# Drawing the filling's course through all of TensorE's work, and loading three input tiles before the factors

## What was changed

In `make_fill`, `own` holds attention's passes of each stretch (one pass of 512 columns for a step's scores, one and a half for the products with V of the stretch before). They are added to the needs that the course is drawn through, and to the running amount. While a group is half done, at most one N or B group may now go beside it. On SyncE's queue, x tiles 4, 5 and 6 and the second half of bv come ahead of the two factor loads, and the simulated landing times are set anew.

```diff
+    width = [1 - trim(c, mt) / 512 for c, p, mt in STEPS]
+    own = [sum(width[2 * j:2 * j + 2]) + (1.5 * sum(width[2 * j - 2:2 * j]) if j else 0.0) for j in range(n)]
+    past = 0.0
     for j in range(1, n + 1):
-        need[j] = max(need[j], need[j - 1])
+        past += own[j - 1]
+        need[j] = max(need[j] + past, need[j - 1])
...
     for j in range(n):
         part = []
+        acc += own[j]
         while lab or queue:
             if lab is None:
-                lab, k = choose(j), 0
+                lab, k, beside = choose(j), 0, 0
...
-        for x in [x for x in queue if x[0] in "NB" and ready(x, j)]:
-
+        for x in [x for x in queue if x[0] in "NB" and ready(x, j)][:1 - beside if lab else None]:
+
+            beside = 1
...
-            task("dma", ("dma", "x", n), 7.5 + 1.4 * n if n < 4 else (34.0, 36.0, 44.0)[n - 4] if n < 7 else 5.0, n >= 7 and ("A", n - 3))
+            task("dma", ("dma", "x", n), 7.5 + 1.4 * n if n < 4 else (37.0, 39.0, 46.0)[n - 4] if n < 7 else 5.0, n >= 7 and ("A", n - 3))
...
-    for name, us in (("wka", 20.0), ("wqa", 27.0), ("wva", 39.0), ("wkb", 47.0), ("wqb", 54.0), ("wvb", 61.0), ("g", 33.0)):
+    for name, us in (("wka", 18.5), ("wqa", 26.0), ("wva", 35.0), ("wkb", 43.0), ("wqb", 50.0), ("wvb", 58.0), ("g", 58.0)):
...
             s.wait_ge(s_w["wq_a"], 16)
-            s.dma_start(out=g1s[:, :].rearrange("p (t n) -> p t n", t=4),
-                        in_=dg1.rearrange("(t p) n -> p t n", p=128)).then_inc(s_g, 16)
-            s.dma_start(out=g2s[:, :].rearrange("p (t n) -> p t n", t=4),
-                        in_=dg2.rearrange("(t p) n -> p t n", p=128)).then_inc(s_g, 16)
             load_x(4)
             load_x(5)
             s.wait_ge(s_w["wv_a"], 16)
             load_x(6)
             load_bv(1)
+            s.dma_start(out=g1s[:, :].rearrange("p (t n) -> p t n", t=4),
+                        in_=dg1.rearrange("(t p) n -> p t n", p=128)).then_inc(s_g, 16)
+            s.dma_start(out=g2s[:, :].rearrange("p (t n) -> p t n", t=4),
+                        in_=dg2.rearrange("(t p) n -> p t n", p=128)).then_inc(s_g, 16)
```

## The program it belongs to

```python
# per core: x is 2048 x 1024 (float32), 16 heads of 64
h = layernorm(x)
Q, K, V = h @ Wq + bq, h @ Wk + bk, h @ Wv + bv
scores = Q @ K.T / sqrt(64) + decay_mask      # causal; -0.25 * log(i - j)
x = x + (softmax(scores) @ V) @ Wo + bo
h = layernorm(x)                              # halves: real, imaginary
W_real, W_imag = unfold(G1_R, G2_R), unfold(G1_I, G2_I)   # 512 x 512, sums of four products
x = x + [hr @ W_real.T - hi @ W_imag.T, hr @ W_imag.T + hi @ W_real.T]
```

## The kernel as it stood

| what | before |
|---|---|
| median time, 3 runs | 615.36 us |
| profiled execution: time / span of its slowest core | 614.41 / 612.8 us |
| TensorE, VectorE, ScalarE busy | 532.2, 475.3, 370.3 us |
| granted TensorE clock, 20 to 40 us, 40 to 60 us, 60 to 80 us | 1.00, 0.57, 1.00 |
| VectorE busy, 40 to 60 us, 60 to 80 us, 80 to 100 us | 11.87, 17.69, 18.50 us of 20 |
| g1 and g2, issue to landing | 11.9, 15.6 us |

### Its profile

The page is one execution under the profiler, slowest core; times in us unless marked ns, Lnnn a source line. Parts: engine busy times, 40 slices in busy tenths (PEclk is TensorE's granted clock), DMA queues, the critical chain, the costliest instruction groups (busy, mean ns, idle before and its releaser), DMA issues.

```text
span 612.8 us, 16752 instructions; the slowest of 8 cores (607.5 to 612.8 us)
## 1 busy us (share of the span) xinstructions
PE 532.2 (87%) x6144; PEld 244.1 (40%) x6144; DVE 475.3 (78%) x840; ACT 370.3 (60%) x508; POOL 36.1 (6%) x44
## 2 busy tenths in 40 slices
PE   1747987979989898999989998889999999999987
PEld 1312333434344344344434444343444444444443
DVE  5417898999999999776777677858788888878682
ACT  2610653557756677675766766747777777777220
POOL 5000000000000000000000020010111110111120
PEclk9985998999999999997999999979999999999999
DMA  8999303100012001002000019773566566656755
GB/s 185 164 203 215 61 2 104 36 2 1 3 41 66 2 3 35 3 2 71 1 3 1 2 18 154 149 132 104 136 141 140 123 139 156 139 128 151 172 103 172
DMA packets 20655, 53.03 MB, mean 87 GB/s; under 512 B 1760, under 2 KB 8928, under 8 KB 20576
## 3 DMA queue, kind: packets, MB, share of 16 engines
q0 software_dynamic: 11888, 25.17, 26.0%
q1 hardware_dynamic: 8688, 26.79, 13.5%
HBM read 51.95 MB, written 8.39 MB: 98 GB/s over the span
## 4 chain that ended last, share of the span: by engine, by line
PE 57%; DVE 14%; DMA 10%; issue 10%; ACT 7%; DVEq 0%; ACTq 0%; SPq 0%; POOL 0%; POOLq 0%
PE gp L991 11%; PE pv L1079 10%; PE stP L1055 9%; PE gp L1031 8%; PE gp L1041 7%; PE gp L1001 5%; ACT PT L931 5%; PE pr L1085 4%; DMA Wq<-wq 4%; DMA Wo<-wo 3%; DMA xrot<-x 3%; DVE PT L798 3%; DVE attnT L815 2%; PE gp L979 1%; DVE stat L660 1%
## 5 line engine op out<-in xcount | busy, mean ns | idle before, releaser
L931 ACT ACTIVATE PT<-stP,negc 128x1024 bf16<-128x1024 f32 (+1 forms) x320 | 301.4, 983 | 141.3 <-PE stP L1057 141.0
L798 DVE TENSOR_TENSOR PT<-PT,decay 128x1024 bf16<-128x1024 bf16 (+1 forms) x320 | 192.0, 606 | 49.2 <-ACT PT L931 47.2
L1079 PE MATMUL pv<-PT,V 128*32 128x256 bf16 (+3 forms) x2560 | 108.3, 262 | 4.7 <-DVE PT L798 3.9
L1055 PE MATMUL stP<-QT,KT 64*128 64x512 bf16 (+1 forms) x320 | 91.0, 354 | 8.5 <-ACT PT L931 8.2
L1057 PE MATMUL stP<-QT,KT 64*128 64x512 bf16 (+1 forms) x320 | 91.4, 355 | 0.0
L1085 PE MATMUL pr<-PT,ones 128*32 128x256 bf16 (+3 forms) x1280 | 84.2, 260 | 0.0
L1001 PE MATMUL gp<-Wv,xnT 128*128 128x512 bf16 x256 | 69.5, 404 | 15.2 <-DVE V L705 8.4
L1079 PEld LDWEIGHTS pv<-PT,V 128*32 128x32 bf16 x2560 | 53.0, 96 | 66.5 <-issue 63.2
L991 PE MATMUL gp<-xnT,Wk 128*128 128x512 bf16 x256 | 67.2, 395 | 4.4 <-DVE xnT L696 1.9
L991 PE MATMUL gp<-xnT,Wq 128*128 128x512 bf16 x256 | 63.8, 380 | 6.1 <-DVE KT L710 4.7
L1031 PE MATMUL gp<-Wo,attnT 128*128 128x512 bf16 x256 | 62.4, 380 | 5.5 <-DVE x L727 2.6
(11 more groups left out here) (67 smaller groups left out, 452.4 us busy)
## 6 DMA issues: line engine op xcount, KB each, us to landing
xrot<-x SPq DMA_DIRECT2D x24, 512.0 KB, 4.8
x<-bfn POOLq DMA_DIRECT2D x16, 512.0 KB, 5.8
out<-outb SPq DMA_DIRECT2D x16, 512.0 KB, 4.0
xrot<-bo POOLq DMA_DIRECT2D x12, 512.0 KB, 5.7
xfirst<-x SPq DMA_DIRECT2D x4, 512.0 KB, 7.1
Wk<-wk POOLq DMA_DIRECT2D x2, 1024.0 KB, 25.8
Wq<-wq POOLq DMA_DIRECT2D x2, 1024.0 KB, 36.1
Wv<-wv POOLq DMA_DIRECT2D x2, 1024.0 KB, 41.7
```

The costliest lines, as they stand in the source:

```text
L798: v.tensor_mul(pt, pt, decay[:, off + no:off + 512].unsqueeze(1).to_broadcast([128, 2, 512 - no])).then_inc(s_pm, 1)
L931: a.activation(p_tile(g, no), st_tile(g, no), AF.Exp, bias=negc[:, c * 8 + p % 2 * 4 + p // 2:][:, 0:1]).then_inc(s_exp, 1)
L1055: t.matmul(stP[g % 2][:, no:512], KT[0:64, ks:ks + 128], QT[0:64, qs + no:qs + 512], start=True, stop=True, tile_position=(0, 0))
L1079: t.matmul(pv[x:x + 32, half * 256 + no // 2:(half + 1) * 256], V[:, vo + h * 64 + half * 32:vo + h * 64 + half * 32 + 32], p_part(g, h, a ...
```

## Measured

About level: a run takes 0.46% less time than it did.

| | before | with the change |
|---|---|---|
| median time | 614.86 us (19 runs) | 612.35 us (19 runs) |
| ratio | | 0.9954, 95% interval 0.9941 to 0.9968 |
| spans of the eight cores, profiled execution | 607.5 to 612.8 us | 601.3 to 612.0 us |

The change is faster, by 2.8 us (0.0046 x 615; the interval is 2.0 to 3.6 us), where 6.5 us (615.36 - 608.9) were forecast. One of the 19 executions of each kernel took 2 to 4% longer than the others (627.82 and 639.78 us, the second with one die at a lower clock); the ratio leaves both out.

A forecast was written before the change was run, and what follows sets the result against it. Bounds: transfers and VectorE's order until the first scores, VectorE and TensorE to some 260 us, then TensorE. Loads 6 us (8 to 10 less 3 to 4) plus course 0.5 us gave 608.9 us, range 604.0 to 613.5.

The forecast's parts named there:

- the term forecast at 6 us: Start of the kernel: moving the factor loads back gains 8 to 10 us at the first scores, 3 to 4 given back.
- the one forecast at 0.5 us: Filling: its new course mostly moves passes between full and trimmed steps; 0.5 us, either way up to 2 us.
- TensorE's wait of 9.01 us: After the Q groups, from 37.43 us: TensorE waits for VectorE's squares, held behind a W step; removing this gains 6 to 9 us.
- what VectorE takes back: Up to 260 us: W steps, some 3 us, move into a nearly full VectorE; 3 to 4 us of the gain given back.
- TensorE is full anyway: Attention's stretches: TensorE is busy 36.28 to 38.63 us of 40, so moving the filling is worth only 0.5 us.

## Afterwards

### Why the prediction was wrong: the gain came from the filling's course, and the loads alone cost time

The forecast was 608.9 us: 8 to 10 us gained by the loads at the first scores, 3 to 4 us of it given back by 260 us, and 0.5 us from the new course. Measured was 0.9954 of the time before, 2.8 us. The direction was right by luck, and so was a time, 612.35 us, that lies inside the stated range of 604.0 to 613.5: the term forecast at 6 us was a loss, and the one forecast at 0.5 us carried the gain. **The new course alone took 0.9923 of the time before, some 4.7 us less; the loads alone took 1.0051, 3.1 us more.** The measured gain is what the second leaves of the first; their sum, 1.6 us, and the measured 2.8 us agree within the intervals. Below, the exponentials are the 320 of attention on ScalarE, counted from 0, and the lead is how much sooner one starts than in the kernel before (medians over the eight cores of one execution each).

**Right: the factors were what held up the start.** The forecast read TensorE's wait of 9.01 us as VectorE's order, with the squares behind a W step whose factors had not landed. The timeline of VectorE before shows that W step and its wait; right behind it stand the squares:

```profile
44.82 0.69 DVE L755 TENSOR_TENSOR wacc<-g1s,g2s 128x512 f32<-128x512 f32 x1 [10.87 <-DMA g2s<-g2t]
```

(g2 was issued at 29.12 us and landed at 44.7; the forecast took the next issue, at 29.9, for it.) With the factors moved back the wait is gone: TensorE takes the squares at 38.02 us and starts V at 39.23 us, as forecast, and at the full clock (1.89 us for 8 passes, 3.59 before). The first scores come at 48.79 instead of 63.43 us. That is 14.6 us, more than the 8 to 10 forecast.

**Wrong: this lead was carried on without asking what the next group needs.** The first scores were taken for the end of the start. Behind the first two score steps comes a Q group that needs the second half of Wq, and in the changed kernel's fixed orders of VectorE and ScalarE the first product with the decay stands behind the statistics of input tile 7, the third exponential behind those of tile 8. In the changed kernel that Q group waits 9.37 us for its weight, until 60.54 us, and then runs at half speed (3.57 us, where 8 passes take 1.89); tile 7 needs 19.81 us from its issue, where the simulation counts 5.0. The tiles' wait is the one that ends last. On the slowest core the scores of the third step, the end of tile 8's statistics on ScalarE (L869) and the exponential (L938) come in this order:

```profile
65.64 0.28 PE L1062 MATMUL stP<-QT,KT 64*128 64x256 bf16 x1
67.99 0.20 ACT L869 ACTIVATE stat<-stat 128x1 f32<-128x1 f32 x1
68.09 0.67 ACT L938 ACTIVATE PT<-stP,negc 128x512 bf16<-128x512 f32 x1
```

It is so on all eight cores: the scores were done at 64.7 us (median), the exponential came at 66.7 us. At the third exponential the lead of 15.6 us is 3.6 us. The DMA share was full in both kernels to 60 us (1.07 before and 1.09 after in 40 to 60 us). The change reordered what lands, and did not bring its end forward: the last weight half landed at 67.5 us before and at 67.2 us after (medians). With the factors kept out of SyncE's queue until the second half of Wq had landed, and the W steps free of the date told below, the kernel took 0.9814 of the time before (604.03 us). Its third exponential came 3.7 us sooner than with that date alone removed, right behind its scores, and all 3.7 us arrived at the last exponential. The Trainium skill's page "Trainium Kernel Development and Optimization", section Key Constraints, says that transfers issued from the queues of SyncE, ScalarE and GpSimd run on the same 16 engines and interleave; the trace agrees: tile 7, 512 KB on SyncE's queue, took 19.81 us behind the 0.75 MB of factors and beside the weights on GpSimd's queue, 10.3 us beside the weights with the factors out of its way, and such a tile 4.8 us in the median over the kernel.

**Wrong in size and place: what VectorE takes back.** The forecast gave 3 to 4 us for W steps spread into a full VectorE. Those steps have a date, though: the factors lie in memory that the third chunk's first normalisation writes. Before, all 56 W steps stood ahead of the product of step 87 in VectorE's program; with the change 14 of them stand behind that of step 91, the last three right ahead of the normalisation. The windows of the running sum's instructions (32 of the 56 steps touch it; stretch, length, VectorE, ScalarE, clock, DMA share, GB/s) show it, the kernel before:

```profile
180.00:260.00 80.00, 6.17 (x9) 3.42 (x6) 0.98 0.07 22
260.00:280.00 20.00, 0.00 (x0) 0.00 (x0) 1.00 0.01 2
```

the changed kernel:

```profile
180.00:260.00 80.00, 10.93 (x16) 4.59 (x8) 0.98 0.07 22
260.00:280.00 20.00, 0.68 (x1) 1.15 (x2) 0.91 0.00 1
```

and the changed kernel with the factors in the place of V's last tiles, which takes the date away, and a W step counted longer in the simulation, which spreads them wider:

```profile
180.00:260.00 80.00, 6.17 (x9) 2.28 (x4) 1.00 0.07 22
260.00:420.00 160.00, 6.17 (x9) 3.42 (x6) 0.98 0.28 58
```

The timeline of VectorE in the changed kernel at this place; L762 and L766 are W steps, L822 is the normalisation:

```profile
256.40 0.68 DVE L762 TENSOR_TENSOR wtmp<-g1s,g2s 128x512 f32<-128x512 f32 x1
...
258.08 0.68 DVE L766 TENSOR_TENSOR wacc<-wacc,wtmp 128x512 f32<-128x512 f32 x1
...
259.88 0.68 DVE L762 TENSOR_TENSOR wtmp<-g1s,g2s 128x512 f32<-128x512 f32 x1
...
261.13 0.68 DVE L766 TENSOR_TENSOR wacc<-wacc,wtmp 128x512 f32<-128x512 f32 x1
...
263.61 1.38 DVE L822 TENSOR_TENSOR attnT<-pv,recip 64x512 bf16<-64x512 f32 x2
```

and that of TensorE:

```profile
265.14 0.40 PE L1086 MATMUL pv<-PT,V 128*32 128x256 bf16 x8 [4.01 <-DVE attnT L822]
```

VectorE has no gap worth naming in these 9 us, W steps among its other work, and TensorE stands 4.01 us until the normalisation sets pv free; on the other cores it is 4.0 us too. From exponential 108 to 116 the changed kernel loses 8.3 us of its lead. The way from one to the other took 12.9 us on every core before, and 19.6 to 21.3 us with the change. With the factors in V's place, so that the W steps may run on into the fourth chunk, it took 14.7 us on every core, and 1.8 us of lead are lost. The loads alone lose 4.5 us there, and with the factors in V's place 0.3 us; their time falls from 1.0051 to 0.9974 of the kernel before. So the W steps crowded before their date are what turned the loads into a loss; how much is the date and how much the wider spread was not tried apart.

**Wrong: "TensorE is full anyway", so the new course is worth 0.5 us, up to 2.** The windows of 40 us that this rested on say 91 to 97% busy, and cannot show gaps of 1 us or where the clock falls. What the course moves is small: the first stretch of a pair of heads, in which the products with V are still the narrow ones of the pair before, gets up to 2.5 passes more (28 of the 32 get more), and most last stretches and some full ones get less. The windows around exponential 120 (stretch, length, TensorE, weight loads, VectorE, ScalarE, GpSimd, clock, DMA share, GB/s), core 0 before, where it starts at 272.1 us:

```profile
270.00:279.00 9.00, 6.45 (x89) 3.23 (x87) 7.64 (x15) 6.27 (x9) 0.00 (x0) 1.00 0.00 0
279.00:286.00 7.00, 6.78 (x68) 3.51 (x70) 3.68 (x7) 2.38 (x3) 0.00 (x0) 0.51 0.25 77
```

the two rows of TensorE's timeline there that begin after a gap of over 1 us:

```profile
274.31 0.81 PE L1001 MATMUL gp<-Wv,xnT 128*128 128x512 bf16 x3 [1.27 <-DVE xnT L696]
278.16 0.33 PE L979 MATMUL gp<-ident_s,xnrot 128*128 128x128 bf16 x3 [1.21 <-DVE V L705]
```

and core 5 with the course alone, where it starts at 271.5 us:

```profile
270.00:279.00 9.00, 7.76 (x120) 4.54 (x118) 7.51 (x15) 6.68 (x11) 0.00 (x0) 1.00 0.19 60
279.00:286.00 7.00, 6.40 (x80) 2.90 (x77) 5.00 (x8) 4.62 (x6) 0.00 (x0) 1.00 0.25 77
```

Before, gaps of 1.27 us (at 273.0) and 1.21 us (at 277.0) come close on one another and the granted clock falls to the half level for the next 7 us; with the new course the second gap is missing and the clock stays. Before, both gaps are there on all eight cores, but the clock falls behind them on six only, for 3.4 or 6.8 us; with the new course the second gap is missing and the clock stays on all eight. So the gaps go before the fall here, and do not always bring it. The page "TensorE: Matmul & The Clock Gate" of the Trainium skill, in Part 1, names two states that one will see, 1.2 and 2.4 GHz, and says that the clock goes by how busy TensorE has been recently; the trace agrees on the two levels (granted 0.5 and 1.00 here). Summed from exponential 32 to the last, mean of the eight cores:

| kernel | length, us | TensorE without a matmul, us | at half the clock, us |
|---|---|---|---|
| before | 429.2 | 32.5 | 12.8 |
| course alone | 423.7 | 29.8 | 4.7 |
| course mirrored | 435.9 | 39.3 | 12.4 |

Of the 5.5 us that the course alone gains here, 2.7 are gaps, and 8.1 us less at half the clock are worth 4 at most, since half of such a time is lost; the two together are 6.7, so not all of it counts. With the course mirrored (attention's passes counted with the opposite sign) 6.7 us were lost here, and the gaps alone grew by 6.8. That time and gaps follow the course is shown by the two signs, 0.9923 and 1.0143 of the time before. The half clock did not follow it both ways: mirrored, it is as before. Over the runs that the ratios count, the mean granted clock was 0.973 before, 0.980 with the course alone and 0.973 mirrored. Why a particular gap opens was read at one place only, where VectorE's evictions ended both; the order of VectorE and ScalarE, which the simulation makes from the course, changed along with it and was not held fixed. The limit of one N or B group beside a half-done one was not tried by itself; on the old course it would change three of the 160 stretches.

### What to carry to other kernels

When a wait is removed, look up what the next two or three groups need and when it lands before counting the lead; a lead in front of a full set of DMA engines lasts until the next landing. Work that is moved back keeps its date: find who overwrites its inputs, and either move them or expect the work to crowd in front of it. A stage that is 95% busy over 40 us may still be uneven: short gaps cost themselves and, close together, often the clock behind them (on six of eight cores at the place looked at), so test a schedule's evenness in both directions.

### What the runs showed of the hardware

The granted clock fell to half for 3.4 or 6.8 us on six of eight cores after two gaps of 1.05 to 1.27 us that began some 4 us apart, in a stretch in which TensorE had work for most of the time; on the other two cores the same gaps brought no fall. A 512 KB load needed 19.81 us behind the factors and beside the weight loads, 10.3 us beside the weight loads, and 4.8 us in the median. The eight cores of one execution of the changed kernel, with the same program and the same amount of work, differ in span and in clock: 601.3 us at a mean clock of 0.987 and 612.0 us at 0.971, though the clock is not all of it (another core took 607.8 us at 0.985).
